# The first tile's rounded input is made ahead of two weight splits, and two blocks of TensorE work change places

## The edit

Three places in the lists move. On ScalarE the two instructions of `norm_hi(0)` go ahead of the two instructions of `down_high(1, ...)`, which split the second group's weights. On TensorE the first tile's `down_high(0, 0)`, the high product of the first group, goes ahead of `transpose_front(1)`, the eight transposes of the second tile's front. In the third tile (t = 2, the one that has no front of a tile t + 2 left to do) the sixth up product, `up_plain(t, 5)`, goes behind `transpose_shares` and `transpose_h(t, 2)`; for the second tile the order stays.

```diff
@@ tensor
             transpose_normed(0)
+            down_high(0, 0)
             transpose_front(1)
-            down_high(0, 0)
             down_high(0, 1)
             down_low(0, 0)
...
                     up_plain(t, 4)
-                    up_plain(t, 5)
+                    if t + 2 < NT:
+                        up_plain(t, 5)
                     transpose_shares(t)
                     transpose_h(t, 2)
                     if t + 2 < NT:
                         transpose_front(t + 2)
+                    else:
+                        up_plain(t, 5)
                     up_plain(t, 6)
                     up_plain(t, 7)
                     transpose_normed(t + 1)
@@ scalar
             exp_k(1)
+            norm_hi(0)
             down_high(1, 0)
             down_high(1, 1)
-            norm_hi(0)
             nc.scalar.preload_act_table_set(GELU_TANH)
```

## What the kernel has to compute

```python
x = x + jnp.tanh(g_xattn[0]) * wkv(time_decay, time_first, _layernorm(x), ctx_2048)
x = x + jnp.tanh(g_ffn[0]) * ffn(_layernorm(x), gate_w, wd, bd, wu, bu, ws_d, bs_d, ws_u, bs_u)

def wkv(time_decay, time_first, k, v):          # a scan along the 256 positions of a sequence
    w, u = -jnp.exp(time_decay), time_first
    ...
        ww = u + kt
        q = jnp.maximum(pp, ww)
        y_t = (e1 * aa + e2 * vt) / (e1 * bb + e2)

def ffn(x, ...):
    probs = softmax(x @ gate_w.T)
    rw, sel = top_k(probs, 2)                   # two of 8 experts, shares normed to 1
    down = jnp.einsum('td,ebd->teb', x, wd) + bd
    h = gelu(down) * combine[:, :, None]
    expert_out = jnp.einsum('teb,edb->td', h, wu) + combine @ bu
    shared = gelu(x @ ws_d.T + bs_d) @ ws_u.T + bs_u
    return expert_out + shared
```

## Baseline

| | before |
|---|---|
| median of 3 runs | 104.34 us |
| lowest and highest of the 3 | 95.27 and 104.53 us |
| the profiled execution: its time | 95.94 us |
| the profiled execution: span of the slowest core | 94.0 us |
| spans of the 8 cores | 92.9 to 94.0 us |
| TensorE matmul (PE) busy | 85.6 us, 91% |
| VectorE (DVE) busy | 70.7 us, 75% |
| ScalarE (ACT) busy | 57.3 us, 61% |
| GpSimd (POOL) busy | 13.1 us, 14% |
| share of the chain that ended last | PE 61%, DMA 12%, DVE 10%, ACT 8% |
| granted TensorE clock, all cores | 0.994 to 1.000 of full speed |

### Its profile

One profiled execution on the slowest core, in us unless ns is written; L12 is line 12 of the kernel. 1 busy time (PEld: TensorE's weight loads), 2 busy tenths in 40 slices (PEclk: granted clock), 3 DMA queues, 4 the chain that ended last, 5 costly groups with the idle time before them and its releaser, 6 DMA issues.

```text
span 94.0 us, 1396 instructions; the slowest of 8 cores (92.9 to 94.0 us)
## 1 busy us (share of the span) xinstructions
PE 85.6 (91%) x447; PEld 67.3 (72%) x447; DVE 70.7 (75%) x172; ACT 57.3 (61%) x119; POOL 13.1 (14%) x32
## 2 busy tenths in 40 slices
PE   5969994969999799999999999999996999999960
PEld 5968993949996346499964566998453579987830
DVE  5457998977989998797999769689856964646230
ACT  5137995999698994544789586368983322252000
POOL 4020044652030005202200020020002000200000
PEclk9999999999999999999999999999999999999999
DMA  0949999999900790000020000002000002000003
GB/s 2 257 109 334 276 324 284 326 373 299 186 18 3 204 334 20 0 7 0 31 80 0 0 0 0 0 0 112 7 0 0 3 0 112 0 0 0 0 0 112
DMA packets 3192, 8.96 MB, mean 95 GB/s; under 512 B 407, under 2 KB 818, under 8 KB 3186
## 3 DMA queue, kind: packets, MB, share of 16 engines
q1 hardware_dynamic: 2978, 8.09, 26.9%
q0 software_dynamic: 208, 0.80, 4.2%
HBM read 7.04 MB, written 1.05 MB: 86 GB/s over the span
## 4 chain that ended last, share of the span: by engine, by line
PE 61%; DMA 12%; DVE 10%; ACT 8%; SPq 3%; issue 1%; DVEq 0%; ACTq 0%
PE up_ps L362 22%; DMA wd_raw<-w_down 12%; PE down_ps L301 7%; PE down_ps L318 7%; PE down_ps L308 7%; PE hT_ps L335 4%; ACT wd_hi L523 3%; DVE wd_lo L783 3%; DVE nd L701 3%; PE up_ps L384 2%; PE up_ps L378 2%; PE up_ps L375 2%; PE front_ps L246 2%; PE down_ps L283 2%; PE down_ps L271 2%; ACT wd_lo L527 2%
## 5 line engine op out<-in xcount | busy, mean ns | idle before, releaser
L362 PE MATMUL up_ps<-wu_raw,h_all 128*128 128x512 f32 x54 | 25.5, 596 | 0.7 <-ACT h_all L509 0.7
L362 PEld LDWEIGHTS up_ps<-wu_raw,h_all 128*128 128x128 f32 x54 | 9.5, 190 | 7.9 <-issue 6.7
L496 ACT ACTIVATE act_h<-down_ps 128x384 f32<-128x384 f32 x12 | 5.9, 492 | 10.8 <-DVE lg L760 7.6
L318 PE MATMUL down_ps<-wd_lo,n_hi 128*128 128x384 f32 (+1 forms) x48 | 11.4, 345 | 0.0
L301 PE MATMUL down_ps<-wd_hi,n_hi 128*128 128x384 f32 (+1 forms) x48 | 10.8, 349 | 0.0
L308 PE MATMUL down_ps<-wd_hi,n_lo 128*128 128x384 f32 (+1 forms) x48 | 10.4, 338 | 0.0
L701 DVE TENSOR_TENSOR_SCAN nd<-decay_row,nd 128x516 f32<-128x516 f32 x8 | 9.8, 1225 | 0.6 <-ACT nd L466 0.4
L301 PEld LDWEIGHTS down_ps<-wd_hi,n_hi 128*128 128x128 f32 x48 | 8.6, 188 | 1.6 <-issue 1.5
L241 PE MATMUL up_ps<-sm 128*128 128x128 f32 x78 | 9.0, 275 | 0.0
L241 PEld LDWEIGHTS up_ps<-sm 128*128 128x128 f32 x78 | 8.9, 192 | 0.0
L308 PEld LDWEIGHTS down_ps<-wd_hi,n_lo 128*128 128x128 f32 x48 | 8.6, 188 | 0.0
(11 more groups left out here) (102 smaller groups left out, 145.1 us busy)
## 6 DMA issues: line engine op xcount, KB each, us to landing
wu_raw<-w_up SPq DMA_DIRECT2D x3, 768.0 KB, 14.2
wd_raw<-w_down SPq DMA_DIRECT2D x2, 768.0 KB, 12.7
xs<-x SPq DMA_DIRECT2D x4, 256.0 KB, 6.1
cv<-ctx SPq DMA_DIRECT2D x4, 256.0 KB, 6.3
wd_raw<-w_down SPq DMA_DIRECT2D x1, 784.0 KB, 8.3
wd_lo<-wd_raw POOLq DMA_DIRECT2D x1, 768.0 KB, 8.1
out<-xs SPq DMA_DIRECT2D x3, 256.0 KB, 2.0
out<-xs SPq DMA_DIRECT2D x2, 128.0 KB, 1.8
```

Source lines behind the costliest of these rows:

```text
L318: nc.tensor.matmul(acc, n_hi[:, c, :], wd_at(wd_lo, g, c), start=False, stop=False)
L362: mm = nc.tensor.matmul(up_ps[:, :], h_all[:, i, :], wu_raw[:, i, :], start=(i == 0), stop=(i == NH - 1))
L496: nc.scalar.activation(act_h[:, g, :, :].rearrange("p i b -> p (i b)"), down_ps[:, g, at:at + GROUP_H], ACT.Gelu).then_inc(gelu_done, 1)
```

## Measured

The edit hardly moved the run time (-0.38%).

| | before | after |
|---|---|---|
| runs timed together | 95.27, 95.29, 95.51 and 104.34, 104.53, 105.01 us | 94.87 to 95.09 us (6 runs) |
| median | 99.93 us | 94.93 us |
| ratio after to before | | 0.9962, interval 0.9945 to 0.998 |
| profiled execution, its time | 95.94 us | 95.09 us |
| span of the slowest core | 94.0 us | 93.3 us |

Three of the six runs of the kernel before lay at 104.3 to 105.0 us, a slower state (among 11 later runs of that kernel two were slow, and two cores of one and four of the other had a granted clock of 0.85 to 0.86), so the ratios and the means of spans leave slow runs out, while the medians count all. The change is worth 0.38% of 95.3 us, 0.36 us. In a second comparison on one chip it gave 0.9949 (0.9929 to 0.9968), 0.49 us.

The account below looks back on a forecast made before the run. From 39 us TensorE almost alone sets the end; before that, in the first tile, ScalarE's n_hi rounding and VectorE's six weight splits. 0.2 plus 0.6 makes 0.8 us, taken from 104.34: 103.5 us, range 94.0 to 104.6.

Parts of the forecast that it names:

- The third tile, forecast 0.6 us: Third tile, TensorE: one up product of 0.86 us covers 0.73 us idle; n_lo may give back 0.1 us; counted 0.6 us.
- The first tile, forecast 0.2 us: First tile: n_hi starts at about 20.15 us, routing 0.1 to 0.3 us earlier, later scaling as much; counted 0.2 us.
- the other half of the step: First tile, TensorE: second high product waits for splits until 22.3 us, began near 22.4 before; group still ends about 24.9 us.

Follow-up runs that it names:

- ScalarE's part alone: Only n_hi put ahead of the second group's weight splits on ScalarE, TensorE's order as before, against the kernel before: 0.9995 (0.9968 to 1.0021), median 96.06 us.
- the whole change's second run: All moves of the change once more, on one chip with the third tile's move alone, against the kernel before: 0.9949 (0.9929 to 0.9968), median 94.92 us.

## Looking back

### Why the prediction was wrong in its size

**The outcome and its cause.** The kernel became faster by 0.36 us of 95.3 (ratio 0.9962, interval 0.9945 to 0.998), where 0.8 us was forecast. All of the gain comes from the third tile, where a product moved behind the h transposes covers TensorE's wait of 0.73 us for the copy of h. With that move alone the kernel took 94.80 us, 0.9926 of the kernel before (0.9899 to 0.9952), against 94.92 us for the whole change on the same chip. The two moves in the first tile (the rounding of n_hi ahead of the second group's weight splits on ScalarE, the first high product ahead of the second tile's front on TensorE) took part of it back. Alone they gave 96.04 us against 96.11, a ratio of 1.0008 (0.9971 to 1.0044), which shows no gain; the mean span of all cores, which scatters less, rose by 0.22 us with them alone (93.39 to 93.61 us) and by 0.29 us when they were added to the third tile's move (92.48 to 92.77 us).

**The third tile, forecast 0.6 us: right.** "One up product of 0.86 us, moved behind them, covers the copy" is what the trace shows. The transposes of the last tile's norm started 0.85 us sooner, counted from the first tile's h transposes (73.98 - 31.94 = 42.04 us before, 73.24 - 32.05 = 41.19 us after, means of the cores). Then VectorE's four splits of up weights still ran when n_hi was ready, and n_lo came later relative to the products: the chain shows 0.93 us for the n_lo product instead of 0.72, and it began 0.97 us behind the high product instead of 0.86 (76.23 - 75.36 and 75.59 - 74.62, means of the cores). Together 0.2 us were given back, where the forecast had 0.1, and about 0.65 us stayed. The Trainium skill says in "Perfetto Trace Analysis", section "Optimization Strategy", to find the gaps on the engine in question "and determine what is blocking execution by identifying the semaphore or semaphores it's waiting on". This case's trace agrees: one named gap of 0.73 us on TensorE was removed without making the copy any faster.

**The first tile, forecast 0.2 us: this step failed.** The forecast said that n_hi, whose input was ready at 20.10 us, waited for the second group's splits until 21.21 us, and that with the new order "VectorE's splits then end before that instead of at 25.28 us, so routing starts with the bias product, 0.1 to 0.3 us earlier". The mechanism is there: in every trace with the new order routing starts 0.04 us behind the bias product instead of 0.33. What failed is the other half of the step, "so TensorE's first group still ends at about 24.9 us". On the core it was worked out on, core 4, this held (4.78 us behind the transposes before, 4.80 us with the new order), but it was worked out on that one core only. On it ScalarE was late: n_hi began 1.01 us behind the normed transposes. That is not how most cores look. Of the 32 core traces with the old order on ScalarE (four profiled executions of 8 cores), 23 had n_hi at most 0.50 us behind, and only one had it later than this core, at 1.25 us. In all nine with more than 0.50 us ScalarE had stood still ahead of the third group's splits until their weights were loaded, on core 4 for 0.95 us (timeline of the kernel before, core 4, 15 to 21 us):

```profile
15.98 0.84 ACT L523 ACTIVATE wd_hi<-wd_raw 128x768 fp32r<-128x768 f32 x1 [0.95 <-DMA wd_raw<-w_down]
```

On core 5 it did not wait there. On such a core the old order was nearly free, because the splits started 1.10 us before the transposes ended and ran in ScalarE's idle time; the new order starts them 0.58 us behind, 1.68 us later. The second high product then waits for them, and the bias product ends 4.80 us behind the transposes instead of 4.39 (mean of the cores before).

Put side by side, the core that was read and a common one, from the end of the normed transposes to the h transposes TensorE waits for:

| | old order | new order (first tile's part alone) | difference |
|---|---|---|---|
| core 4 (the one read) | 12.43 us | 12.19 us | 0.24 us sooner |
| core 5 | 11.87 us | 12.18 us | 0.31 us later |

The forecast was right for core 4. Over the cores the new order took 12.18, 12.22 and 12.23 us in three traces, the old one 12.08, 11.93 and 11.82 us: 0.27 us more in the mean of these means. The mean span of all cores felt the same, 0.22 and 0.29 us. The time, which is that of the slowest core, felt less: 0.12 us between the medians of the two kernels timed side by side, and 0.19 us between the means of their slowest cores' spans (93.12 against 92.93 us). That the slowest core tends to be one where ScalarE is late, so that the loss on the others counts only in part, fits the first profile (cores 0 and 4, with 1.25 and 1.01 us, were its two slowest at 94.0 us), but no run isolated it.

The Trainium skill, "PSUM — Partial Sum Buffer", section "Engine vs sequencer instructions", says: "ScalarE/VectorE/GpSimdE queues are strict FIFO." The traces agree: with n_hi ahead of the splits ScalarE stood idle for 1.05 us, from 19.26 us on, although the splits' weights had landed by 17.8 us (issued at 5.3 us, 12.5 us to landing, core 1 of the changed kernel), and the splits could not use the time.

**The exchange on TensorE.** The forecast put the new place of the second tile's front, behind the first high product, at no price. By itself it has one: with only this exchange made and ScalarE's order as before, the bias product ended 5.12 us behind the transposes instead of 4.39, and the kernel took 96.43 us against 96.11 (1.0028, 0.9999 to 1.0057), with 0.53 us more in the mean span of all cores. Beside the early n_hi it is neutral: 4.80 us with both moves, 4.81 us with ScalarE's alone, as the splits are then the last to come.

**The sum.** Forecast 0.2 + 0.6 = 0.8 us, a ratio of 0.992. Measured 0.36 and 0.49 us in the two comparisons. The third tile's move alone measured 0.87 us (0.0091 of 96.11) and 0.71 us (0.0074 of 95.47) by the slowest core, 0.64 us by the mean span of all cores on both chips, and 0.64 us in the traces: 0.75 us up to the start of the last tile's n_lo product (44.29 less 43.54), less 0.11 us by which that product took longer (0.99 us against 0.88 in the timelines). The first tile's term has the wrong sign: 0.64 less 0.29 us is 0.35 us, and the mean span fell by 0.35 us with the whole change (93.12 to 92.77 us). How much of the 0.29 us reaches the slowest core is known only roughly, 0.12 to 0.19 us.

**The time itself.** 103.5 us was taken from the median of 104.34 us, and all runs of the changed kernel lay between 94.86 and 95.09 us. That distance is none of the change's doing, since three of the six runs of the kernel before lay at 95.27 to 95.51 us; only the ratio tells anything about the change.

### What to carry to other kernels

Before a wait is priced, read it on every core. A wait of 1.01 us on the core that the profile shows was at most 0.5 us in 23 of 32 traces of single cores, because it depended on whether ScalarE had been held up by a load before, and where it had not, the item to be moved away had been filling idle time.

On an engine that works through its list in order, moving an item that waits ahead of one that is ready turns its wait into idle time and delays the ready one by the wait and the item: here 1.05 us idle and 1.68 us of delay for 0.34 to 0.60 us of earlier start. Moving a ready item of TensorE behind the one whose result another engine still has to copy is the opposite case, and brought nearly the whole 0.73 us.

### What the runs showed of the hardware

The DMA that adds into the third group's low weights landed 7.6 to 9.7 us after its issue, over the 8 cores of all eight profiled executions, for the same 768 KB. Where it was late, TensorE waited for it in the first tile, with the old order (0.44 us on core 0 of the kernel before) and with the new: on core 1 of the run of ScalarE's part alone, the slowest of that run with 94.4 us, the timeline (26 to 33 us) has

```profile
28.57 0.62 PE L318 MATMUL down_ps<-wd_lo,n_hi 128*128 128x384 f32 x2 [1.04 <-DMA wd_lo<-wd_raw]
```

and on core 3 of the whole change's second run, its slowest with 93.1 us, the same wait was 0.49 us. It raises the mean of 12.33 us in the table: 32.90 - 19.75 = 13.15 us on that one core. I had not expected a second event in the first tile that differs by a microsecond from core to core within one execution.
